# A vision-transformer layer with experts: values and gate logits made by tile of tokens, attended rows added on VectorE, experts chosen on VectorE

### What does this kernel compute?

```python
h = tokens_of(x)                                   # layernorm, W_proj, layernorm, class token, positions
h = _layernorm(h + attn(h, Wq, bq, Wk, bk, Wv, bv, Wo, bo))

qkv = (h @ W_qkv + b_qkv).reshape(B, S, 3, 16, 16)
attn_out = softmax(q @ k / 4) @ v                  # 16 heads of 16
gate = softmax(h @ W_gate + b_gate)
top_g, top_i = top_k(gate, 2)
combine = sum(one_hot(top_i, 8) * top_g[..., None])
expert_out = einsum('bsd,edf->bsef', h, W_experts) + b_experts
moe_out = einsum('bsef,bse->bsf', expert_out, combine)
out = _layernorm(h + attn_out + moe_out)
```

### Which lines change?

- Values are made by tile: two products of 74 or 111 rows and 256 columns. In layer 1 the gate weights stand beside the value weights, so that the logits come out of the same products as 8 more columns. ScalarE copies the values into `vrow`, a row per token that already holds the zeros and ones, and 16 DMA copies in each layer, one for each image and parity, bring these rows into the partition groups of `vbd`. They are issued on SyncE's queue, behind the loads of the weights.
- The attended rows of layer 1 are transposed and added on VectorE to the residual.
- The marks of the chosen experts are made on VectorE, in three instructions for each tile.
- Layer 1 makes queries and keys in three batches.
- The warm-up products have 400 columns for 512; the patch weights come in three pieces for two; ScalarE runs one Exp on a column at its start; PSUM banks and the order on every engine are set anew (of the orders only TensorE's in layer 1 is shown).

```diff
...
-BATCHES = (((0,), (1,), (2,)), ((0, 1), (2,)))
+BATCHES = (((0,), (1,), (2,)), ((0,), (1,), (2,)))
...
-IDLE = 512
+IDLE = 400
...
-        wb = sb("wb", [P, DC, 3 * D])
+        wb = sb("wb", [P, DC, 3 * D + E])
...
+        vrow = sb("vrow", [FULL, TILES, 2, HP, 2, VW])
         vbd = sb("vbd", [BOTH, B, HP, 2, VW])
...
-                cut = slice(k * FC // 2, (k + 1) * FC // 2)
+                cut = slice(k * FC // 3, (k + 1) * FC // 3)
                 sp.dma_start(wp[:, cut, :], a["wp"][:, cut, :]).then_inc(in_wp[k], 16)
+
+            def send_values(L, t):
+
+                sp.wait_ge(v_sb, 2 * (TILES * L + t + 1))
+                if L == 0:
+                    sp.wait_ge(ones_made, 2)
+                    sp.wait_ge(gap_zero, 1)
+                else:
+                    sp.wait_ge(o_ps, PAIRS_OF_TILE[t][-1] + 1)
+                for i in range(IN_TILE[t]):
+                    for g in range(2):
+                        sp.dma_start(vbd[UPPER * g:UPPER * g + S, IMAGE0[t] + i, :, :, :],
+                                     vrow[S * i:S * (i + 1), t, g, :, :, :]).then_inc(in_v[t], 16)
...
-                pool.memset(vbd[:, :, :, :, :], 0.0).then_inc(values_zero, 1)
+                pool.memset(vrow[:, :, :, :, :, :], 0.0).then_inc(values_zero, 1)
...
-            def choose(t):
-                m = ROWS[t]
-                pool.wait_ge(topi_made, t + 1)
-                pool.tensor_copy(topf[0:m, t, :], topi[0:m, t, 0:TOP]).then_inc(topf_made, 1)
-                pool.wait_ge(topf_made, t + 1)
-                if t == 0:
-                    pool.wait_ge(iota_made, 1)
-                for k in range(TOP):
-                    pool.tensor_scalar(chosen[0:m, t, k, :], iota[0:m, :], topf[0:m, t, k:k + 1], 1.0, ALU.is_equal, ALU.mult
-                                       ).then_inc(pick_made, 1)
-                pool.wait_ge(pick_made, TOP * (t + 1))
-                pool.tensor_tensor(chosen[0:m, t, TOP, :], chosen[0:m, t, 0, :], chosen[0:m, t, 1, :], ALU.add
-                                   ).then_inc(chosen_made, 1)
...
-            def values_out(L, p):
-                act.wait_ge(v_ps, pair_no(L, p) + 1)
-                if L == 0 and p == 0:
+            def values_out(L, t):
+                m = ROWS[t]
+                act.wait_ge(v_ps, TILES * L + t + 1)
+                if L == 1:
+
+                    act.wait_ge(lg_made, t + 1)
+                    act.wait_ge(in_v[t], 16 * 2 * IN_TILE[t])
+                if L == 0 and t == 0:
                     act.wait_ge(values_zero, 1)
-                if L == 1:
-                    act.wait_ge(o_ps, p + 1)
                 for g in range(2):
-                    q0 = UPPER * g
-                    act.activation(vbd[q0:q0 + S, 2 * p:2 * p + 2, :, g, 0:HD],
-                                   bank(VALUES[L][p])[q0:q0 + S, 0:2 * P].rearrange("p (i h v) -> p i h v", i=2, v=HD), ACT.Copy
-                                   ).then_inc(v_sb, 1)
+                    act.activation(vrow[0:m, t, g, :, g, 0:HD], bank(VALUES[L][t])[0:m, P * g:P * (g + 1)].rearrange("p (k v) -> p k v", v=HD),
+                                   ACT.Copy).then_inc(v_sb, 1)
...
+            def first_use():
+                act.wait_ge(idle_made, 1)
+                act.activation(spare[:, :], idle[:, 0:1], ACT.Exp).then_inc(table_in, 1)
...
-            def values(L, p):
-                b, w = VALUES[L][p], (wa, wb)[L]
-                pe.wait_ge(tT_sb, TILES * L + TILES_OF_PAIR[p][-1] + 1)
-                if p == 0:
+            def values(L, t):
+
+                m, n0, b, w, cols = ROWS[t], ROW0[t], VALUES[L][t], (wa, wb)[L], (D, D + E)[L]
+                pe.wait_ge(tT_sb, TILES * L + t + 1)
+                if t == 0:
                     pe.wait_ge((in_wa, in_wb)[L], 16)
-                take(b, v_sb, 2 * (pair_no(L, p) + 1))
-                for i in range(2):
-                    n0 = S * (2 * p + i)
-                    for c in range(DC):
-                        for g in range(2):
-                            q0 = UPPER * g
-                            last = pe.matmul(bank(b)[q0:q0 + S, i * P:(i + 1) * P], tT[L][:, c, n0:n0 + S],
-                                             w[:, c, 2 * D + P * g:2 * D + P * (g + 1)], start=(c == 0), stop=(c == DC - 1))
+                take(b, v_sb, 2 * (TILES * L + t + 1))
+                for c in range(DC):
+                    last = pe.matmul(bank(b)[0:m, 0:cols], tT[L][:, c, n0:n0 + m], w[:, c, 2 * D:2 * D + cols], start=(c == 0), stop=(c == DC - 1))
                 last.then_inc(v_ps, 1)
...
             def attend(L, p):
                 pe.wait_ge(p_sb, half_no(L, p, 1) + 1)
-                pe.wait_ge(v_sb, 2 * (pair_no(L, p) + 1))
+                for t in TILES_OF_PAIR[p]:
+                    pe.wait_ge(in_v[t], 16 * 2 * IN_TILE[t] * (L + 1))
                 if L == 0 and p == 0:
                     pe.wait_ge(ones_made, 2)
                 take(OUT, o_sb, pair_no(L, p) + 1)
...
-            def turn_outputs(p):
-                pe.wait_ge(o_sb, p + 1)
-                b = OUTPUTS[p]
-                take(b, a_sb, DC * (p + 1))
+            def turn_outputs(L, p):
+                pe.wait_ge(o_sb, pair_no(L, p) + 1)
+                b = OUTPUTS[L][p]
+                take(b, *((a_sb, DC * (p + 1)), (at_made, p + 1))[L])
                 for c in range(DC):
                     last = pe.transpose(bank(b)[:, c * P:c * P + BOTH], osb[:, p, c * P:(c + 1) * P], ident[0:BOTH, 0:BOTH])
                 last.then_inc(a_ps, 1)
-
-            def add_attended(p):
-
-                pe.wait_ge(o_sb, pair_no(1, p) + 1)
-                place = ident[0:BOTH, :].rearrange("p (i q) -> p i q", i=2)[:, :, 0:S]
-                for c in range(DC):
-                    last = pe.matmul(bank(SUM[c])[:, PT * p:PT * (p + 1)], osb[:, p, c * P:(c + 1) * P], place, start=False, stop=False)
-                last.then_inc(at_ps, 1)
...
-            def gates(t):
-                m, n0 = ROWS[t], ROW0[t]
-                pe.wait_ge(tT_sb, TILES + t + 1)
-                take(GATES[t], lg_made, t + 1)
-                for i in range(DC):
-                    last = pe.matmul(bank(GATES[t])[0:m, 0:E], tT[1][:, i, n0:n0 + m], wg[:, i, :], start=(i == 0), stop=(i == DC - 1))
-                last.then_inc(g_ps, 1)
...
             attend(0, 3)
             turn_tokens(1, 0)
             project(1)
-            turn_outputs(3)
-            gates(0)
+            turn_outputs(0, 3)
             values(1, 0)
+            keys(1, 0)
             project(2)
+            queries(1, 0)
             turn_tokens(1, 1)
-            gates(1)
-            keys(1, 0)
-            queries(1, 0)
-            turn_weights(0)
-            turn_tokens(1, 2)
             values(1, 1)
             scores(1, 0)
+            turn_weights(0)
             queries(1, 1)
-            gates(2)
+            turn_tokens(1, 2)
+            keys(1, 1)
             values(1, 2)
+            turn_probs(1, 0, 0)
+            keys(1, 2)
             scores(1, 1)
+            queries(1, 2)
             turn_weights(1)
-            turn_probs(1, 0, 0)
             turn_probs(1, 0, 1)
-            keys(1, 1)
-            values(1, 3)
             attend(1, 0)
+            turn_weights(2)
             turn_probs(1, 1, 0)
-            turn_probs(1, 1, 1)
-            turn_weights(2)
-            scores(1, 2)
             offsets()
             spread_weights(0)
+            turn_probs(1, 1, 1)
+            turn_outputs(1, 0)
+            scores(1, 2)
+            attend(1, 1)
             spread_weights(1)
             spread_weights(2)
-            add_attended(0)
-            attend(1, 1)
-            scores(1, 3)
             spread_weights(3)
             experts(0)
+            scores(1, 3)
             turn_probs(1, 2, 0)
+            turn_probs(1, 2, 1)
             experts(1)
             experts(2)
-            turn_probs(1, 2, 1)
+            experts(3)
             turn_probs(1, 3, 0)
             turn_probs(1, 3, 1)
-            add_attended(1)
+            spread_weights(4)
             attend(1, 2)
-            spread_weights(4)
             spread_weights(5)
             spread_weights(6)
-            experts(3)
+            experts(4)
+            experts(5)
+            attend(1, 3)
             spread_weights(7)
-            add_attended(2)
-            attend(1, 3)
-            experts(4)
-            add_attended(3)
-            experts(5)
             experts(6)
+            turn_outputs(1, 1)
+            turn_outputs(1, 2)
+            turn_outputs(1, 3)
             experts(7)
             turn_back(0)
...
+                dve.memset(vbd[GAP0:UPPER, :, :, :, :], 0.0).then_inc(gap_zero, 1)
...
-                dve.wait_ge(g_ps, t + 1)
+                dve.wait_ge(v_ps, TILES + t + 1)
                 if t == 0:
                     dve.wait_ge(in_bg, 16)
```

(207 more changed lines are left out.)

### What does the profiler show before the change?

How to read it: one execution, slowest core, us unless ns; L and a number is a source line. 1 busy time by engine, 2 the same in 40 slices (tenths; PEclk the granted TensorE clock), 3 DMA queues, 4 the chain that set the end, 5 groups by cost and what they waited for, 6 DMA issues and landing times.

```text
span 97.1 us, 2592 instructions; the slowest of 8 cores (94.5 to 97.1 us)
## 1 busy us (share of the span) xinstructions
PE 84.6 (87%) x868; PEld 65.5 (67%) x868; DVE 52.9 (54%) x129; ACT 30.9 (32%) x88; POOL 22.8 (24%) x53
## 2 busy tenths in 40 slices
PE   2996989999999999899499999999999999997400
PEld 2335766796797888668299779967778868874200
DVE  3062578428797277746648378767920492001860
ACT  0006251124455878434321778612123100000000
POOL 5983074821500000112641404000000000000360
PEclk9999999999999999999957999999999999999965
DMA  0999999995000000000000000000000000000013
GB/s 6 234 204 283 251 321 377 379 324 219 0 0 7 3 0 7 0 7 0 3 0 0 0 7 3 0 7 0 0 0 0 7 0 0 0 0 0 0 34 95
DMA packets 2449, 6.74 MB, mean 69 GB/s; under 512 B 381, under 2 KB 1254, under 8 KB 2310
## 3 DMA queue, kind: packets, MB, share of 16 engines
q1 hardware_dynamic: 2292, 6.50, 22.5%
q10 hardware_dynamic: 146, 0.09, 0.4%
HBM read 6.28 MB, written 0.31 MB: 68 GB/s over the span
## 4 chain that ended last, share of the span: by engine, by line
PE 83%; issue 5%; DVE 4%; POOL 2%; ACT 1%; POOLq 1%; DVEq 0%; ACTq 0%
PE ps L722 17%; PE ps L596 12%; PE ps L565 9%; PE ps L617 7%; PE ps L644 7%; PE ps L534 6%; PE ps L655 6%; PE ps L632 5%; PE ps L714 2%; PE ps L672 2%; PE ps L682 2%; PE ps L575 2%; PE ps L584 2%; POOL rstd L308 1%; PE ps L544 1%
## 5 line engine op out<-in xcount | busy, mean ns | idle before, releaser
L722 PE MATMUL ps<-xw,we 128*128 128x296 f32 x64 | 17.1, 418 | 0.0
L722 PEld LDWEIGHTS ps<-xw,we 128*128 128x128 f32 x64 | 11.8, 190 | 3.5 <-issue 0.2
L306 POOL TENSOR_SCALAR ve<-mv 111x1 f32<-111x1 f32 (+1 forms) x6 | 1.1, 190 | 50.0 <-DVE mv L1019 31.7
L565 PE MATMUL ps<-wp,xT 128*111 128x256 f32 (+1 forms) x36 | 8.8, 384 | 0.9 <-DVE xT L869 0.9
L420 ACT ACTIVATE pT<-ps 101x296 f32<-101x296 f32 x16 | 6.5, 415 | 9.3 <-PE ps L644 9.1
L928 DVE TENSOR_REDUCE mx<-ps 101x16 f32<-101x592 f32 x8 | 6.2, 772 | 5.2 <-PE ps L632 5.0
L916 DVE SCALAR_TENSOR_TENSOR kz<-ps,cst 128x444 f32<-128x444 f32 (+2 forms) x10 | 6.6, 706 | 3.0 <-PE ps L596 3.0
L644 PE MATMUL ps<-cst,prob 101*101 101x101 f32 x64 | 7.8, 260 | 0.0
L406 ACT ACTIVATE vbd<-ps 37x256 f32<-37x256 f32 x16 | 6.2, 386 | 4.3 <-PE ps L617 4.1
L644 PEld LDWEIGHTS ps<-cst,prob 101*101 101x101 f32 x64 | 6.7, 168 | 1.1 <-issue 0.4
L565 PEld LDWEIGHTS ps<-wp,xT 128*111 128x111 f32 (+1 forms) x36 | 5.7, 172 | 2.5 <-issue 1.4
(11 more groups left out here) (98 smaller groups left out, 124.9 us busy)
## 6 DMA issues: line engine op xcount, KB each, us to landing
we<-in_we SPq DMA_DIRECT2D x1, 2048.0 KB, 15.9
wp<-in_wp SPq DMA_DIRECT2D x2, 384.0 KB, 6.2
wa<-in_wa SPq DMA_DIRECT2D x1, 768.0 KB, 11.1
wb<-in_wb SPq DMA_DIRECT2D x1, 768.0 KB, 12.2
xr<-in_xr SPq DMA_DIRECT2D x2, 336.0 KB, 8.2
rows<-in_rows SPq DMA_DIRECT2D x1, 336.0 KB, 9.6
wa<-in_wa SPq DMA_DIRECT2D x1, 256.0 KB, 10.6
xr<-in_xr SPq DMA_DIRECT2D x1, 240.0 KB, 3.9
```

Of the source, the lines that this page charges most:

```text
L565: last = pe.matmul(bank(b)[0:XW[t], 0:D], xT[t][:, f, :], wp[:, f, :], start=(f == 0), stop=(f == FC - 1))
L722: last = pe.matmul(bank(SUM[c])[:, 0:NTOK], we[:, i, e * D + c * P:e * D + (c + 1) * P], xw[:, e, i, :], start=False, stop=(e == E - 1 and ...
```

### What were the times without the change?

| | before |
|---|---|
| time, median of 3 runs | 100.01 us (99.42 to 100.21) |
| the profiled execution's own time | 100.33 us |
| span of its slowest core (core 0) | 97.1 us |
| spans of cores 0 to 7 | 97.1, 94.8, 94.9, 94.5, 94.5, 94.6, 97.1, 96.9 us |
| mean granted TensorE clock of cores 0 to 7 | 0.962, 0.978, 0.979, 0.981, 0.977, 0.982, 0.962, 0.961 |
| TensorE busy (matmul), 868 matmuls | 84.6 us, 87% |
| VectorE, ScalarE, GpSimd busy | 52.9, 30.9, 22.8 us |
| chain that ended last: TensorE's share | 83% |
| the six warm-up products at the start | 5.46 us of the chain |
| granted clock, slices 21 and 22 of 40 (48.6 to 53.4 us) | 0.5 and 0.7, 0.9 or more in the slices around them |
| landing of the 2 MB of expert weights | 16.3 us after the issue; DMA traffic ends near 24 us |
| VectorE busy from 56 to 68 us | 9.0 of 12 us |

### Faster or slower?

Slower: a run takes 21.6% more time than it did.

The changed kernel takes 121.67 us (median of 10 runs, 120.56 to 125.75), the kernel before 100.02 us (10 runs). The ratio is 1.216, with a 95% interval of 1.210 to 1.222: about 21.6 us slower, where 4 us less was forecast. The profile of the changed kernel is of an execution in a slower state that some executions show (123.49 us), so the delays read from it add up to somewhat more than 21.6 us.

What follows compares the result with a forecast made beforehand. TensorE was taken as the bound, busy for 87% of the span and 83% of the chain. Savings of 1.9, 1.1, 1.3, 1.0 and 0.7 us sum to minus 6.0; 2.0 given back leaves 96.0 us, range 93.5 to 99.3.

Steps and rivals of the forecast that it cites:

- the 2.0 us that it gave back: Allowance against the 6.0 us saved, for VectorE's added work in layer 1 and a DMA between ScalarE and the attention.
- a DMA between ScalarE and the attention: Copies of the values, put on the path to the attention; covered by the 2.0 us given back, with no separate size.
- 2.8 us of new work on VectorE: In layer 1, some 1.5 us of choosing and 1.3 us of adding, where VectorE was already busy for 9.0 of 12 us.
- values, gate products and additions of attended rows: TensorE work saved: values by tile minus 1.9 us, separate gate products about minus 1.1, additions turned into transposes minus 1.3.
- the third batch of queries and keys: Extra TensorE work in layer 1, about 1.2 us at full clock; included in a joint term of minus 1.0 us.
- the shorter warm-up: Warm-up products give up to 1.2 of their 5.46 us, of which 0.7 us was taken.
- the gate product of 0.53 us "and two like it": Separate gate products leave TensorE's list, 0.53 us and two like it, taken as about minus 1.1 us.
- queries and keys that fill the hole at the residual norms: Tile 0's keys and queries fill that wait; with smaller batches at full clock for 185 tokens at 0.5, minus 1.0 us.
- such a rival: Layer 1: VectorE's list and copies cost TensorE 5 us, clock 3; about 102 us; slower by over 1% had chance 0.12.

### Why was the prediction wrong?

The prediction was 96.0 us (93.5 to 99.3), 4 us faster; the kernel takes 121.67 us.

**The step that failed: the copies were given no price of their own.** The prediction let the copies of the values share in the 2.0 us that it gave back, as "a DMA between ScalarE and the attention", beside 2.8 us of new work on VectorE, without a size, a rate or a number of them. They are the main cause of the loss. A copy has 37 rows, one image, and 37 doesn't split: each copy ran on one DMA engine, at some 23 GB/s, and the twelve for tiles 1 and 2 of layer 0 needed 23.6 us from first issue to last landing. TensorE was ready for those of tile 1 as early as 4.4 us after the first issue (38.5 against 34.1 us); it stood still for 14.6 us, and its clock was at half when it went on. With the copies left out the kernel took 101.65 us, 20.0 us less. With 48 rows in each, 30% more bytes and nothing else changed, it took 106.74 us; with 38 rows, a single row more, 110.35 us, at some 46 GB/s. The diff said enough to ask the question: 32 transfers of 37 rows, a number that shares no factor with sixteen engines. The kernel before pads its tiles to a multiple of 16 rows for its loads and stores.

**A smaller part: issue and landing.** With 48 rows a copy still took 0.6 us to issue and landed 2.0 us after its issue began, and the attention still waited 2.5 us. The 48-row kernel lies 5.1 us above the one without copies.

**The work taken from TensorE was sized nearly right, and brought little.** The prediction took off 4.3 us for values, gate products and additions of attended rows, and counted 1.2 us more for the third batch of queries and keys, which leaves 3.1; the shorter warm-up was to give 0.7. One term of it doesn't come out of the row that it names: the gate product of 0.53 us "and two like it" would be 1.6 us, and not the 1.1 that was taken; that of tile 2 took 0.30 us in the chain of the kernel before. On cores whose clock did not fall TensorE's busy time is 78.5 us without copies against 81.5 us before, 3.0 us less, of which 0.5 is the warm-up, so 2.5 for the 3.1. But in the stretch from the end of layer 0's attention to the first expert products TensorE's idle time grew from 1.85 to 4.15 us: it was busy for 19.1 of 23.25 us there, against 20.85 of 22.7 us before. On these cores the two spans are 93.9 and 94.5 us.

**The gain from a clock kept high did not come.** The prediction took 1.0 us, the third batch included, for queries and keys that fill the hole at the residual norms, where the clock had fallen to 0.5. There it holds: without copies the granted clock from 42 to 60 us is 1.00 on all eight cores. But new waits in layer 1 (on the slowest core 1.26 us for the spread keys, 0.92 and 0.41 us for probabilities) came later, and then the clock was at 0.53 to 0.62 for 11 us on seven of eight cores. The prediction had named such a rival: VectorE's longer list and the copies make TensorE wait some 5 us in layer 1, the clock falls behind these waits for another 3, and the time is 102 us. That VectorE's list and the clock cost something in layer 1 came true. But TensorE waited for no copy in layer 1: all 14.6 us of such waits came in layer 0, where the rival had none, and they alone are three times its 5 us. For the marks on VectorE the runs give some 1.4%: the kernel without copies went from a ratio of 1.018 to 1.004 when they went back to GpSimd.

**What stays open.** The kernel without copies and with the marks on GpSimd is still no faster than the kernel before, though TensorE has less to do. VectorE's additions of attended rows don't hold the waits that are left, as the first of them starts at 63.87 us, behind these waits. Whether the new order of layer 1 or its three batches of queries and keys hold them was not tried.

### What carries over to other kernels?

A DMA copy has a throughput of its own, set here by how its rows split over the engines: look at the number of rows before the bytes. With 37 rows, a prime number, the copies moved 23 GB/s; with 48 they moved 78 GB/s in the mean of 33 to 39 us and were held by their issue, and the padding cost only bytes. When the work taken off the busiest engine comes with a step of another kind on its path, price that step by its size, its rate and the count that queues on one engine, not by its latency. And a product saved in a stage in which TensorE then waits for VectorE is worth nothing, or less than nothing if the clock falls behind the wait.

### What did the runs show of the hardware?

- A copy of 37 rows between partitions ran at some 23 GB/s, one of 38 rows at some 46, and copies of 48 rows reached 123 GB/s in slices of 0.43 us, with the issue as the limit. With copies backed up, issuing one took up to 2.57 us of the queue's time instead of 0.56.
- VectorE's cast of 111 x 2 elements took 0.92 us instead of 0.17 when it began under GpSimd's addition over 592 columns, and ended with it; in the changed kernel the same cast took 1.06 us under the same addition. The Trainium skill, "SBUF — State Buffer", section "SBUF: two separate sides", says that some VectorE instructions and GpSimd's take a shared pair of ports for the whole of an instruction, and that the loser waits; the two ends, 53.99 and 53.96 us, agree.
- In the kernel without copies, waits of 1.26, 0.25, 0.92 and 0.41 us (the slowest core), none of them long, were followed by about half clock on seven cores and by nothing on the eighth, with the same program and nearly the same waits (1.26, 0.25, 0.93 and 0.41 us). The fall cost some 4.3 us: cores 0 to 2, level with core 3 before it, end 4.3 to 4.7 us behind its 93.9 us. Why core 3 was spared is not shown.
